# A macaron transformer block on eight cores: the four engine orders of stage two drawn up anew

## The edit

The four texts that list the steps of stage two, one for each engine, are replaced by others. The steps in each list are the same, in another order; the code behind the steps, the buffers, the banks and the semaphores stay.

```diff
 STAGE2_POOL = """
-    q_scale:1 q_scale:2 divide_x:1 scale_x:1 divide_h:0.0-3 scale_h:0.0-3 divide_h:1.0-1 divide_x:2 scale_x:2
-    scale_h:1.0 l_scale:0.0 scale_h:1.1 l_scale:0.1 divide_h:1.2-3 l_scale:1.0-1 scale_h:1.2-3 features:0.0-2
-    mult1:0.1 features:0.3 features:1.0 mult1:0.3 mult2:0.1 mult2:0.3 features:1.1 l_scale:2.0 mult1:1.1 den:0
-    divide:0 l_scale:2.1 mult2:1.1 x_plus:0 l_scale:0.2 den:1 features:1.2-3 divide:1 mult1:1.3 mult2:1.3 l_scale:1.2
-    den:2 divide:2 x_plus:1 q_scale:3 l_scale:2.2 divide_x:3 x_plus:2 q_scale:4 scale_x:3 divide_x:4 q_scale:5
-    scale_x:4 divide_x:5 scale_x:5 divide_h:2.0-3 scale_h:2.0-2 divide_h:3.0-2 scale_h:2.3 divide_h:3.3 scale_h:3.0-3
+    q_scale:1 divide_x:1 q_scale:2 scale_x:1 divide_h:0.0-1 scale_h:0.0 divide_h:0.2 scale_h:0.1 divide_h:0.3
+    divide_x:2 scale_h:0.2-3 divide_h:1.0-1 scale_x:2 scale_h:1.0 l_scale:0.1 scale_h:1.1 l_scale:0.0 divide_h:1.2-3
+    l_scale:1.0-1 scale_h:1.2-3 features:0.0-3 mult1:0.3 l_scale:2.0-1 mult1:0.1 mult2:0.3 mult2:0.1 features:1.0-1
+    den:0 divide:0 mult1:1.1 features:1.2-3 mult2:1.1 l_scale:0.2 mult1:1.3 den:1 divide:1 x_plus:0 mult2:1.3
+    l_scale:1.2 den:2 divide:2 x_plus:1 q_scale:3 l_scale:2.2 divide_x:3 x_plus:2 q_scale:4 scale_x:3 divide_x:4
+    q_scale:5 scale_x:4 divide_x:5 scale_x:5 divide_h:2.0-2 scale_h:2.0-1 divide_h:2.3 divide_h:3.0 scale_h:2.2
+    divide_h:3.1-2 scale_h:2.3 scale_h:3.0 divide_h:3.3 scale_h:3.1-3
 """
 STAGE2_ACT = """
-    silu:0.0-2 size_x:1 q_xT:1 magic:0.0 silu:0.3 magic:0.1 silu:1.0 magic:0.2 silu:1.1 magic:0.3 hT:0.0-2 magic:1.0-1 hT:0.3 size_x:2
-    q_xT:2 hT:1.0 silu:1.2-3 hT:1.1 z:0 zT:0 magic:1.2-3 project:0.0-2 hT:1.2 project:0.3 hT:1.3 z:1 zT:1
-    project:1.0-1 attT:0 z:2 zT:2 project:1.2-3 z2:0 z2T:0 attT:1 gelu:0.0-3 z2:1 attT:2 z2T:1 gelu:1.0-3 z2:2 z2T:2
-    gelu:2.0-3 size_x:3 q_xT:3 size_x:4 silu:2.0-1 q_xT:4 size_x:5 silu:2.2-3 q_xT:5 magic:2.0 silu:3.0 magic:2.1-2 silu:3.1 hT:2.0 silu:3.2
-    magic:2.3 magic:3.0 silu:3.3 hT:2.1 magic:3.1 hT:2.2 magic:3.2 hT:2.3 magic:3.3 hT:3.0-3
+    silu:0.0 size_x:1 silu:0.1-3 magic:0.0 q_xT:1 magic:0.1 silu:1.0-1 magic:0.2-3 size_x:2 hT:0.0-3 magic:1.0-1
+    q_xT:2 silu:1.2-3 hT:1.0-1 z:0 magic:1.2 zT:0 magic:1.3 project:0.0-1 hT:1.2 project:0.2-3 hT:1.3 z:1 z:2 zT:1
+    project:1.0 zT:2 project:1.1-3 attT:0 z2:0 z2T:0 attT:1 gelu:0.0-3 z2:1 attT:2 z2T:1 gelu:1.0-2 z2:2 gelu:1.3
+    z2T:2 size_x:3 gelu:2.0-3 q_xT:3 size_x:4 silu:2.0-1 size_x:5 q_xT:4 silu:2.2-3 q_xT:5 magic:2.0-1 silu:3.0-1
+    magic:2.2 silu:3.2-3 magic:2.3 magic:3.0 hT:2.0-1 magic:3.1 hT:2.2 magic:3.2 hT:2.3 hT:3.0 magic:3.3 hT:3.1-3
 """
 STAGE2_DVE = """
-    q_stats:1 q_apply:1 q_stats:2 scales_x:1 h:0.0 h_max:0.0 round_x:1 h_over:0.0 bias:0 h_inv:0.0 h:0.1 h_max:0.1
-    h_over:0.1 h:0.2 h_inv:0.1 h_shift:0.0 h_max:0.2 h_over:0.2 h:0.3 h_inv:0.2
-    h_shift:0.1 h_max:0.3 h_over:0.3 h:1.0 h_inv:0.3 h_shift:0.2 operands:0 h:1.1
-    h_round:0.0 h_shift:0.3 h_round:0.1-3 h_max:1.0-1 h_over:1.0-1 h_inv:1.0-1 q_apply:2 scales_x:2
-    h_shift:1.0 round_x:2 h_round:1.0 q_x:0 l_stats:0 h_shift:1.1 h_round:1.1 l_apply:0 h:1.2
-    h_max:1.2 h:1.3 q_x:1 shift:0.1 h_max:1.3 h_over:1.2-3 h_inv:1.2-3 l_stats:1 l_apply:1
-    h_shift:1.2 h_shift:1.3 h_round:1.2-3 shift:1.1 mult1:0.0 sum1:0.0 q_x:2 mult1:0.2 l_stats:2 sum1:0.2
-    sum1:0.1 mult2:0.2 sum1:0.3 sum2:0.2 mult2:0.0 sum2:0.1 sum2:0.0 sum2:0.3 mult1:1.0 l_apply:2 invert:0
-    sum1:1.0 shift:2.1 mult2:1.0 sum1:1.1 sum2:1.0 x1:0 x1_stats:0 sum2:1.1 shift:0.2 invert:1 mult1:1.2 sum1:1.2
-    mult2:1.2 sum1:1.3 x1:1 sum2:1.2 x1_stats:1 sum2:1.3 shift:1.2 invert:2 l_x:0 q_stats:3 x1:2 x1_stats:2 q_apply:3
-    shift:2.2 scales_x:3 l_x:1 q_stats:4 round_x:3 q_apply:4 scales_x:4 l_x:2 q_stats:5 round_x:4 q_apply:5 scales_x:5
-    h:2.0 h_max:2.0 round_x:5 h_over:2.0 h:2.1 h_inv:2.0 h_max:2.1 h:2.2 h_over:2.1 h_max:2.2 h_inv:2.1 h_over:2.2
-    h_inv:2.2 h:2.3 h_max:2.3 h_over:2.3 h_inv:2.3 h_shift:2.0-1
-    h_round:2.0-1 h_shift:2.2 h:3.0 h_max:3.0 h_round:2.2 h_over:3.0 h:3.1 h_inv:3.0 h_max:3.1
-    h_over:3.1 h_inv:3.1 h:3.2 h_max:3.2 h_over:3.2 h_shift:2.3 h_inv:3.2 h_round:2.3
-    h:3.3 h_max:3.3 h_over:3.3 h_shift:3.0 h_inv:3.3 h_round:3.0 h_shift:3.1 h_round:3.1
-    q_x:3 h_shift:3.2-3 h_round:3.2-3 q_x:4 q_x:5
+    q_stats:1 q_apply:1 scales_x:1 q_stats:2 h:0.0 round_x:1 h:0.1 h_max:0.0-1 h_over:0.0 q_apply:2 h_over:0.1
+    h_inv:0.0-1 h:0.2-3 h_max:0.2-3 h_shift:0.0 h_over:0.2-3 h_round:0.0 h_shift:0.1 h:1.0 h_inv:0.2 h_round:0.1
+    h_inv:0.3 h:1.1 h_max:1.0 scales_x:2 h_max:1.1 h_over:1.0-1 h_inv:1.0-1 h_shift:0.2-3 h_round:0.2-3 bias:0
+    round_x:2 q_x:0 h_shift:1.0-1 h_round:1.0 l_stats:0 h:1.2 h_round:1.1 h_max:1.2 h:1.3 h_max:1.3 h_over:1.2
+    shift:0.1 h_over:1.3 h_inv:1.2 operands:0 h_inv:1.3 q_x:1 l_apply:0 h_shift:1.2 l_stats:1 h_round:1.2
+    h_shift:1.3 l_apply:1 h_round:1.3 mult1:0.0 sum1:0.0 mult1:0.2 shift:1.1 q_x:2 sum1:0.2 l_stats:2 mult2:0.2
+    mult2:0.0 shift:2.1 sum1:0.3 sum2:0.0 sum1:0.1 sum2:0.3 sum2:0.2 sum2:0.1 mult1:1.0 invert:0 sum1:1.0-1 x1:0
+    x1_stats:0 mult2:1.0 shift:0.2 sum2:1.0-1 mult1:1.2 invert:1 sum1:1.2-3 mult2:1.2 sum2:1.2 x1:1 x1_stats:1
+    sum2:1.3 l_apply:2 shift:1.2 invert:2 l_x:0 q_stats:3 x1:2 x1_stats:2 q_apply:3 shift:2.2 scales_x:3 l_x:1
+    q_stats:4 round_x:3 q_apply:4 scales_x:4 l_x:2 q_stats:5 round_x:4 q_apply:5 scales_x:5 h:2.0-1 round_x:5
+    h_max:2.0-1 h_over:2.0-1 h_inv:2.0 h:2.2 h_inv:2.1 h_max:2.2 h:2.3 h_max:2.3 h_over:2.2 h_shift:2.0-1 h_over:2.3
+    h_inv:2.2 h_round:2.0-1 h_inv:2.3 h:3.0-1 h_max:3.0-1 h_over:3.0-1 h_shift:2.2 h_inv:3.0-1 h:3.2 h_round:2.2
+    h_max:3.2 h:3.3 h_max:3.3 h_over:3.2-3 h_shift:2.3 h_shift:3.0 h_inv:3.2-3 h_round:2.3 h_round:3.0 h_shift:3.1-2
+    h_round:3.1-2 q_x:3 h_shift:3.3 h_round:3.3 q_x:4 q_x:5
 """
 STAGE2_PE = """
-    gateup:0.0-2 q_xT:1 gateup:0.3 gateup:1.0-1 hT:0.0 down:0.0 hT:0.1-2 down:0.1 hT:0.3 down:0.2-3 q_xT:2 hT:1.0
-    gateup:1.2 down:1.0 gateup:1.3 hT:1.1 down:1.1 zT:0 qkv:0.0-2 hT:1.2 qkv:0.3 hT:1.3 down:1.2-3 zT:1 qkv:1.0-1
-    attT:0 wo:0 zT:2 qkv:1.2-3 z2T:0 attT:1 fc:0.0-1 wo:1 proj:0.0-1 fc:0.2-3 proj:0.2-3 attT:2 z2T:1 wo:2 fc:1.0-2
-    proj:1.0 fc:1.3 proj:1.1-3 z2T:2 fc:2.0-1 proj:2.0-1 fc:2.2-3 proj:2.2-3 q_xT:3 gateup:2.0-1 q_xT:4 gateup:2.2-3
-    gateup:3.0 q_xT:5 gateup:3.1 hT:2.0 gateup:3.2 down:2.0 gateup:3.3 hT:2.1 down:2.1 hT:2.2 down:2.2 hT:2.3 down:2.3
-    hT:3.0 down:3.0 hT:3.1 down:3.1 hT:3.2-3 down:3.2-3
+    gateup:0.0-3 q_xT:1 gateup:1.0-1 hT:0.0-1 down:0.0 hT:0.2 down:0.1 hT:0.3 down:0.2-3 q_xT:2 gateup:1.2-3
+    hT:1.0-1 down:1.0-1 zT:0 qkv:0.0-2 hT:1.2-3 qkv:0.3 down:1.2-3 zT:1 zT:2 qkv:1.0-3 attT:0 wo:0 z2T:0 fc:0.0
+    attT:1 fc:0.1 wo:1 fc:0.2-3 proj:0.0-3 attT:2 z2T:1 wo:2 fc:1.0-3 proj:1.0-2 z2T:2 proj:1.3 fc:2.0-3 proj:2.0-3
+    q_xT:3 gateup:2.0-1 q_xT:4 gateup:2.2-3 q_xT:5 gateup:3.0-3 hT:2.0-2 down:2.0-2 hT:2.3 hT:3.0 down:2.3 hT:3.1
+    down:3.0 hT:3.2 down:3.1 hT:3.3 down:3.2-3
 """
```

## The computation

```python
# x: (16, 512, 128); 16 heads of 8
x = x + 0.5 * l2_attention(layernorm(x))          # L0_ffn
x = x + masked_attention(layernorm(x))            # L0_attn
x = x + 0.5 * l2_attention(layernorm(x))          # L0_ffn
x = x + 0.5 * fp4_ffn(layernorm(x))               # stage two begins here
x = x + linear_attn_and_mlp(layernorm(x))
x = x + 0.5 * fp4_ffn(layernorm(x))

def fp4_linear(x, w):                             # blocks of 16 along the last dim
    scale = max(max(abs(block)) / 6, 1e-12)
    q = grid[searchsorted(mid, abs(block / scale))] * sign(block) * scale
    return q(x) @ q(w).T
def fp4_ffn(x):                                   # 128 -> 352 -> 128
    return fp4_linear(silu(fp4_linear(x, w_gate)) * fp4_linear(x, w_up), w_down)
def linear_attn_and_mlp(q_x):
    q, k, v = (ln(q_x) @ w + b, split in heads)
    fq, fk = elu(q) + 1, elu(k) + 1
    # per token, over its 16 heads:
    kv = einsum("bhnd,bhne->bnde", fk, v); qkv = einsum("bhnd,bnde->bhne", fq, kv)
    attn = qkv / (fq . fk.sum(heads) + 1e-6)
    x = q_x + attn @ wo + bo                      # q_x here is already normalised
    return x + gelu(ln(x) @ fc_w + fc_b) @ proj_w + proj_b
```

## The kernel as it stood

| | |
|---|---|
| median of three runs | 482.67 us (480.32 to 482.85) |
| profiled execution, its time | 482.79 us |
| profiled execution, span of the slowest core | 481.1 us (all cores 473.8 to 481.1) |
| busy, whole span | PE 357.9, DVE 396.5, ACT 317.5, POOL 166.7 us |
| busy, 365 to 400 us | PE 13.53, DVE 28.23, ACT 12.33, POOL 30.42 us; granted clock 0.66 |
| busy, 400 to 420 us | PE 14.77, DVE 15.08, ACT 9.53, POOL 11.86 us; granted clock 0.50 |
| busy, 462 to 481.1 us | PE 12.45, DVE 10.06, ACT 6.55, POOL 8.96 us; granted clock 0.92 |

### One profiled run, no edit

How to read it: one execution, slowest core, us unless ns; L and a number is a source line. 1 busy time by engine, 2 the same in 40 slices (tenths; PEclk the granted TensorE clock), 3 DMA queues, 4 the chain that set the end, 5 groups by cost and what they waited for, 6 DMA issues and landing times. The chain is left out here.

```text
span 481.1 us, 6843 instructions; the slowest of 8 cores (473.8 to 481.1 us)
## 1 busy us (share of the span) xinstructions
PE 357.9 (74%) x2012; PEld 161.3 (34%) x2019; DVE 396.5 (82%) x904; ACT 317.5 (66%) x813; POOL 166.7 (35%) x251
## 2 busy tenths in 40 slices
PE   1378788688899998999788788726686506696875
PEld 1142121221254445453222212123372203374454
DVE  4889999999999669929999999685886897675883
ACT  4439999899839654699899999913336502533532
POOL 4810100112014531551111000133565996633673
PEclk9767999989999999999999999976677955589879
DMA  4552240002500241044013300002000000000001
GB/s 117 129 169 74 83 131 25 1 2 95 157 34 3 91 139 60 14 130 148 0 52 109 127 0 1 1 1 67 0 1 1 1 0 0 1 1 1 1 0 44
DMA packets 18175, 24.19 MB, mean 50 GB/s; under 512 B 3767, under 2 KB 15418, under 8 KB 17274
## 3 DMA queue, kind: packets, MB, share of 16 engines
q1 hardware_dynamic: 18138, 23.76, 16.5%
HBM read 16.74 MB, written 6.82 MB: 49 GB/s over the span
## 5 line engine op out<-in xcount | busy, mean ns | idle before, releaser
L619 ACT ACTIVATE exps<-ring,f_negmax 128x512 f32<-128x512 f32 x256 | 172.8, 786 | 8.5 <-DVE f_negmax L824 8.5
L824 DVE TENSOR_REDUCE f_negmax<-ring 128x1 f32<-128x512 f32 x256 | 156.7, 676 | 8.8 <-PE ring L1022 8.0
L1022 PE MATMUL ring<-qs,ks 125*128 125x512 bf16 x256 | 83.4, 391 | 23.9 <-ACT exps L619 20.8
L619 ACT ACTIVATION_READ_ACCUMULATOR exps<-ring,f_negmax 128x1 f32 x256 | 78.2, 306 | 0.0
L1035 PE MATMUL f_av<-exps,f_vs 128*32 128x512 f32 x512 | 66.9, 620 | 4.6 <-POOL f_vs L542 4.2
L542 POOL TENSOR_TENSOR f_vs<-f_v,f_inv 128x64 f32<-128x64 f32 x32 | 9.5, 296 | 150.6 <-DVE f_inv L831 150.6
L1022 PEld LDWEIGHTS ring<-qs,ks 125*128 125x128 bf16 x256 | 21.4, 97 | 104.7 <-ACT exps L619 90.8
L912 DVE TENSOR_REDUCE a_mx<-ring 128x1 f32<-128x384 f32 (+3 forms) x88 | 49.7, 630 | 0.1
L1051 PE MATMUL ring<-ks,qs 125*128 125x128 bf16 (+3 forms) x128 | 28.0, 301 | 2.8 <-ACT exps L619 1.1
L1070 PE MATMUL ring<-qs,ks 128*128 128x128 bf16 (+3 forms) x121 | 22.0, 296 | 1.2 <-issue 0.3
L1035 PEld LDWEIGHTS f_av<-exps,f_vs 128*32 128x32 f32 x512 | 12.0, 110 | 29.1 <-issue 20.2
(11 more groups left out here) (254 smaller groups left out, 734.1 us busy)
## 6 DMA issues: line engine op xcount, KB each, us to landing
ks<-scratch_k SPq DMA_DIRECT2D x36, 96.0 KB
qs<-scratch_q SPq DMA_DIRECT2D x36, 96.0 KB
ks<-scratch_k SPq DMA_DIRECT2D x18, 192.0 KB
qs<-scratch_q SPq DMA_DIRECT2D x18, 192.0 KB
scratch_q<-parts_q SPq DMA_DIRECT2D x6, 384.0 KB, 3.2
scratch_k<-parts_k SPq DMA_DIRECT2D x6, 384.0 KB, 2.5
scratch_q<-parts_q SPq DMA_DIRECT2D x6, 256.0 KB, 3.9
x<-in_L_attn_x SPq DMA_DIRECT2D x2, 256.0 KB, 4.4
```

Source lines behind the costliest of these rows:

```text
L619: act.activation(pt[q % NBUF][:, j, i * SEQ:(i + 1) * SEQ], bank("f_scores", n, r), ACT.Exp, bias=f_negmax[:, r % 16:r % 16 + 1], accum_ou ...
L824: dve.tensor_reduce(f_negmax[:, r % 16:r % 16 + 1], bank("f_scores", n, r), AX.X, ALU.max, negate=True).then_inc(f_max_done, 1)
L1022: pe.matmul(dst, ks[b][0:MROW, h, kb * P:(kb + 1) * P], qs[b][0:MROW, h, :], start=True, stop=True).then_inc(f_sc_pe, 1)
```

## A guess before measuring

Stage two was taken as a dependent zigzag over four in-order queues, bound by waits, with no engine full for long. Terms 6 + 2.5 + 2 = 10.5 us off 482.7 gave 472 us, range 466 to 479.

## Measured

The kernel now needs 2.6% less time.

| | before | after |
|---|---|---|
| median of four runs | 482.2 us (480.32 to 482.85) | 469.22 us (468.32 to 470.75) |
| ratio after / before | | 0.9742, 95% interval 0.9713 to 0.9772 |
| profiled execution, its time | 482.79 us | 468.94 us |
| span of the slowest core | 481.1 us | 467.2 us (all cores 463.1 to 467.2) |

What follows compares the result with a forecast made beforehand.

Steps and rivals of the forecast that it cites:

- the attention: Stage two's attention: unit 0's denominators and divide go ahead of GpSimd's product, projections stop waiting; unit 0's MLP ends about 6 us earlier.
- the turn to the second feed-forward: Unit 3's size of x goes before four GELUs, ending VectorE's 4.38 us idle; TensorE's last MLP products then bind, about 2.5 us remain.
- the end: End of stage two: waits of hT:2.0 (2.96 us) and each down (0.63 us) overlapped by other TensorE work; 2 us taken.
- The case against: ScalarE's z:2 before zT:1 stalls for unit 2's statistics; TensorE meets the half clock, 11.5 us more, about 484 us.

## Afterwards

### Why the time was forecast well and its source was not

The kernel took 469.2 us where 472 us were forecast, within the range of 466 to 479. But the sum, 6 us from the attention, 2.5 from the turn to the second feed-forward and 2 from the end, came near in its total and not in its terms; that the total held is luck, since a missing term and a failed one nearly cancelled.

**The main cause lies in the first feed-forward, for which the sum had no term.** With the new orders in that section alone the kernel gained 9.6 us (472.26 against 481.83, ratio 0.9795, interval 0.9756 to 0.9834), out of 13.0. Single steps back in their old places show how. With ScalarE's size of x (an absolute value in the quantising of x) behind the third SiLU in its list and the turn of x ahead of the fourth gate and up product in TensorE's, 5.4 us were lost: VectorE, which carries the quantising, waited 2.96 and 1.64 us again, and the first normalised input of the attention came 4.2 us later. With one step of 0.16 us, the shift that this input needs, put behind an update that waits for TensorE, the input came 2.0 us later and 5.65 us were lost. With VectorE's side work on biases and weights moved back it came 1.1 us later. The three come to 7.3 us at that input, where the whole change brings it 6.9 us forward. In time the first two sum to more than the section gives, and they share a part: in either kernel four of the eight cores ended some 3 to 5 us after the others. In the one with the late shift these four ran unit 0's MLP at a granted clock of 0.50 from 413 to 419 us, the others at 0.95 to 1.00; and TensorE, after a wait of 2.36 us instead of 0.69, ran the projections at the half clock, from the first pair on two cores (1.62 us instead of 0.88) and from the second on six. The prediction found a wait exactly like these at the second feed-forward; the first it put at nothing without a reason, though the wait of 2.06 us for the size of x stood in the trace.

**The failed term is the attention.** The prediction let the new lists run with the old durations and found 6 us. With the new orders of the attention alone the kernel lost 1.8 us (ratio 1.0034, interval 1.0015 to 1.0052). The step that failed is "the same durations". The two waits that the term was made of did go: the denominators of unit 0 had stood 3.8 us behind a product on GpSimd and the second layernorm's output 2.9 us behind projections on ScalarE, and 0.5 and 0 us were left. But in the new order small steps of GpSimd and VectorE fell beside products of the other engine and waited for them: the denominators took 1.43 us instead of 0.47, the reciprocal root for the second layernorm 2.07 instead of 1.02, and its shift on VectorE 2.57 instead of 0.15, 4.4 us more in a row. Two other shifts, 0.16 us each when alone, took 2.56 us on most cores, and the sums that the denominators need were ready 23.25 us after the first product instead of 21.32. With the three shifts moved away from the products the second layernorm's output came 3.0 us earlier and the time fell from 469.2 to 467.2 us, with intervals that overlap; the first of them moved alone gave 467.4. The Trainium skill, page SBUF — State Buffer, section Who interferes with whom, says that a VectorE instruction with two inputs from SBUF shares a read port with a GpSimd instruction that reads, and that whichever starts first keeps the other out until it is done; the trace agrees (one shift began at 379.80, 0.06 us after the product, and both ended within 0.03 us). How much of the later sums is due to the shifts and how much to the clock was not separated: moving the shifts brought them to 19.74 us, and with the old attention behind the new first feed-forward, where the projections ran at the full clock, they were ready after 19.05.

**The turn to the second feed-forward was understood.** The size of x behind four GELUs in ScalarE's list, for which VectorE waited 4.38 us, was named as the wait, and TensorE's last MLP products as what would bind next; both are so in the trace. From unit 0's update to the turn of x the time fell by 3.67 us where 2.5 were forecast: those products ended about 1.0 us earlier as well, counted from unit 0's update.

**The end was understood too, and undersized.** From the turn of x to the last update 3.1 us were saved where 2 were forecast. TensorE's idle time of 2.96 us for GpSimd ahead of the first turn of h is gone there, and the gate products that stood behind it take 0.86 us a pair, at the full clock, instead of 1.54. With the turn and the end new alone the kernel gained 5.2 us (ratio 0.9881) against 4.5 in the forecast.

**The case against did not come.** It held that ScalarE, made to wait for unit 2's normalised input while unit 1's stood ready, would stall and leave TensorE's MLPs at the half clock. ScalarE did stall, for 7.34 us, and the projections of the second sequence ran at the half clock (1.62 us a pair); but the denominators of unit 0 began 0.5 us after their sums all the same, and from 412 to 434 us the granted clock was 0.92 (20.93 busy us of 22). In the kernel with the late shift, whose attention began 2 us later, four cores did run unit 0's MLP at the half clock, as said above.

### What to carry to other kernels

Where every engine has a fixed order, go through all stretches of the changed lists in the trace for one pattern, a cheap step that others wait for standing behind a step that waits itself, before pricing any of them; the one found first need not be the dearest. Lists that hold the same steps up to a point on every engine can be swapped section by section, and that tells in three runs where a gain arises. When a new order brings steps of VectorE with two SBUF inputs beside long GpSimd steps, their durations do not carry over: price them by the neighbour's length; small GpSimd steps beside VectorE's products grow as well. And look at each core before a median: the 4.6 us by which the late shift delayed the median core stood for four cores at 2.1 to 2.7 us and four at 6.5 to 7.4.

### What was not expected of the hardware

A step on two columns took 2.56 us beside a GpSimd product, sixteen times its 0.16 us alone, while VectorE's reductions kept their 1.34 us. And a delay grew on the way, on some cores alone: the first attention input late by 2.0 us ended as 2.1 to 2.7 us on four cores and as 6.5 to 7.4 on the other four. On all eight TensorE's idle time before the projections was 2.36 instead of 0.69 us and the projections fell to 1.2 instead of 2.4 GHz, two cores at the first pair and six at the second; the four late ones were still at the half clock in unit 0's MLP, though core 1 and core 2, one of each kind, had both waited some 8.8 us for its input. What parted them no run shows. The Trainium skill, page TensorE: Matmul & The Clock Gate, Part 1, says that the clock has these two levels and goes by how busy TensorE has been; the rows agree on the levels, with 1.62 and 0.88 us for the same pair of matmuls.
